# Listing an attention kernel's instruction order from estimated engine times

## The diff under test

The fixed pattern is replaced by a list scheduler inside `Plan`. It keeps an estimated clock for the two row halves of TensorE, for ScalarE and for VectorE, and for every bank the time at which its reader is through. At each step it looks at what could come next (a maximum, a projection piece, a score, a run of value steps), how long each would have to wait for its bank or operand by these estimates, and takes the first in a fixed order of preference that would not wait; if all would, the one that waits least. A change between products on row halves, value products and whole-array products costs `DRAIN + LOAD` in the estimate. Value steps are taken in runs of three (two and two for a unit's last four tiles), scores may be at most four tiles ahead of values, and turns are placed behind value runs. Maxima are counted for each row half apart, and the half is chosen by which is free first. The closing reductions of a unit's maxima become a step of their own, `collect`. Keys and queries that a unit needs must be through two units earlier, which `ensure` brings about. The instructions themselves, their shapes and counts, the banks and the buffers stay as they were.

```diff
--- before.py
+++ after.py
@@ -34,13 +34,14 @@
         self.L0, self.UNITS = B * UB, 2 * B * UB
         self.B, self.UB, self.QT, self.KT, self.NT, self.CT, self.NC = B, UB, QT, KT, NT, CT, NC
         self.NM, self.CHUNKS, self.LEAD, self.chunks_of_keys = NM, CHUNKS, LEAD, chunks_of_keys
-        self.max_turn, self.now, self.turns, self.slow = 0, 0, [], []
+        self.max_at, self.now, self.turns, self.slow = [0, 0], 0, [], []
         self.current, self.at, self.budget = None, 0, 0.0
 
-        ends = list(range(1, NT, 2))
-        if NT % 2:
-            ends[-1] = NT - 1
-        self.ends = ends
+        self.free, self.last, self.mode = [0.0, 0.0], 0.0, "whole"
+        self.vector_free = self.scalar_free = self.work_free = self.value_free = 0.0
+        self.ring_free, self.score_free, self.exp_end = [0.0] * RING, [0.0, 0.0], {}
+        self.emitted, self.finished, self.values_done, self.at_unit = set(), set(), 0, -1
 
 
...
+    def max_open(self, half, ahead):
+        unit = self.max_at[half] // (self.CHUNKS // 2)
+        return unit < self.UNITS and unit <= self.at_unit + ahead and ("turn q", unit) in self.emitted and \
+            unit - self.max_at[1 - half] // (self.CHUNKS // 2) < 2
+    def maximum(self, half):
+        each = self.CHUNKS // 2
+        unit, m = divmod(self.max_at[half], each)
+        self.max_at[half] += 1
+        bank = self.ring_turn % len(self.ring_owner)
+        self.enter("half", half, self.ring_free[bank])
+        end = self.spend(half, self.MAX)
+        self.ring("max", unit, half, m)
+        self.vector_free = max(self.vector_free, end + self.HOP) + self.REDUCE
+        self.ring_free[bank] = self.vector_free + self.HOP
+        if m == each - 1 and self.max_at[1 - half] >= self.max_at[half]:
+            self.step("collect", unit)
+            self.vector_free += 700
+            self.turns.append((self.vector_free + 300, "turn m", unit))
+    DRAIN, LOAD, HOP = 95, 107, 100
+    SCORE, MAX, EXP, REDUCE, VALUE = 213, 168, 560, 523, 427
+    TURN = {"turn q": 436, "turn m": 110, "turn o": 218, "turn att": 436, "turn x": 436, "turn mask": 436}
+    def enter(self, mode, half=None, earliest=0.0):
+        if self.mode != mode:
+            t = max(self.free) + self.DRAIN + self.LOAD
+            self.free, self.last, self.mode = [t, t], t, mode
+        if half is None:
+            t = max(max(self.free), earliest)
+            self.free, self.last = [t, t], t
+        else:
+            self.last = self.free[half] = max(self.free[half], self.last, earliest)
+    def spend(self, half, ns):
+        self.free[half] += ns
+        return self.free[half]
+    def begins(self, mode, half=None):
+        if self.mode != mode:
+            return max(self.free) + self.DRAIN + self.LOAD
+        return max(self.free) if half is None else max(self.free[half], self.last)
+    def turn(self, entry):
+        self.turns.remove(entry)
+        name, kind = entry[1:], entry[1]
+        bank = self.ring_turn % len(self.ring_owner)
+        self.enter("whole", None, max(entry[0], self.ring_free[bank]))
+        end = self.free[0] + self.TURN[kind]
+        self.free, self.last = [end, end], end
+        self.ring(*name)
+        if kind in ("turn att", "turn x"):
+            self.scalar_free = max(self.scalar_free, end + self.HOP) + 600
+            self.ring_free[bank] = self.scalar_free + self.HOP
+        else:
+            self.vector_free = max(self.vector_free, end + self.HOP) + 550
+            self.ring_free[bank] = self.vector_free + self.HOP
+        if kind == "turn o" and name[1] % self.UB == self.UB - 1:
+            z = name[1] // self.UB
+            self.step("bias att", z)
+            self.turns += [(self.vector_free + 800, "turn att", z, q) for q in range(self.QT)]
+    def ready_turns(self, at):
+        for entry in sorted(self.turns, key=lambda x: x[0]):
+            if entry[0] <= at and self.turn_allowed(entry):
+                self.turn(entry)
+    def turn_allowed(self, entry):
+        return entry[1] != "turn o" or not any(x[1] == "turn att" for x in self.turns)
+    def need(self, *name):
+        if name not in self.emitted:
+            self.turn(next(x for x in self.turns if x[1:] == name))
 
...
+    def last_unit(self, seq):
+        return self.UB * seq + self.UB - 1 if seq < self.B else self.L0 + 2 * (seq - self.B) + 1
...
+        kind, n = name[:2]
+        if kind == "v" and n >= 2 and self.values_done < self.NT * (self.last_unit(n - 2) + 1):
+            return False
+        if kind == "q" and n >= self.L0 // 2:
+            return ("turn x", n // 4 - self.B, self.QT - 1) in self.emitted
+        if kind == "o":
+            return ("turn att", n, self.QT - 1) in self.emitted
...
-    def background(self, part):
...
+    def choose(self):
+        if self.current is None:
+            choice = next((x for x in self.todo if self.ready(x)), None)
+            return choice[2] if choice else None
+        return self.current[2]
+    def work_wait(self):
+        if self.choose() is None:
+            return None
+        return max(0.0, self.work_free - self.begins("half")) if self.current is None else 0.0
+    def background(self):
+        if self.current is None:
+            choice = next(x for x in self.todo if self.ready(x))
+            self.todo.remove(choice)
+            self.current, self.at = choice, 0
+            self.enter("half", None, self.work_free)
+        name = self.current[2]
+        cost = self.COST[name[0]]
+        _, n, single = self.tiles_of(name)
+        self.enter("half" if self.at < 2 * n * self.KT else "whole")
+        end = self.free[0] + cost
+        self.free, self.last = [end, end], end
+        self.budget -= cost
+        self.at += 1
+        if self.piece(name, self.at - 1):
+            self.current = None
+            self.flush()
+    def ensure(self, *name):
+        while name not in self.finished:
             if self.current is None:
-                choice = next((x for x in self.todo if self.ready(x)), None)
-                if choice is None:
-                    self.budget = 0.0
-                    return
-                if self.budget < self.COST[choice[2][0]] / 2:
-                    return
-                self.todo.remove(choice)
-                self.current, self.at = choice, 0
-            cost = self.COST[self.current[2][0]]
-            if self.budget < cost / 2:
-                return
-            self.budget -= cost
-            self.at += 1
-            if self.piece(self.current[2], self.at - 1):
-                assert self.now <= self.current[0] + 2, (self.current, self.now)
-                self.current, self.stopped = None, True
-                self.flush()
+                entry = next(x for x in self.todo if x[2] == name)
+                assert self.ready(entry), (name, self.now)
+                self.todo.remove(entry)
+                self.todo.insert(0, entry)
+            self.background()
...
+    def enter_unit(self, u):
+        L0, UB, QT = self.L0, self.UB, self.QT
+        self.at_unit = u
+        if u + 2 < self.UNITS:
+            for g in range(self.NM // 2):
+                self.ensure("k", self.seq_of(u + 2), g)
+            self.step("stack", u + 2)
+            self.ensure("q", (u + 2) // 2)
+            self.turns.append((self.vector_free + 2000, "turn q", u + 2))
+        if u < L0 - UB and u % UB == 0:
+            self.step("load xt", u // UB + 1)
+        if u + 4 >= L0 and (u + 4) % UB == 0 and u + 4 < self.UNITS:
+            self.turns += [(self.vector_free, "turn x", (u + 4 - L0) // UB, q) for q in range(QT)]
+        for half in (1, 0):
+            while self.max_at[half] < self.CHUNKS // 2 * (u + 1):
+                self.maximum(half)
+        self.need("turn m", u)
+    def score(self, s, half):
+        u, i = divmod(s, self.NT)
+        n = 2 * s + half
+        self.enter("half", half, self.score_free[n % 2])
+        end = self.spend(half, self.SCORE)
+        self.step("score", u, i, half)
+        self.scalar_free = max(self.scalar_free, end + self.HOP) + self.EXP
+        self.score_free[n % 2] = self.scalar_free + self.HOP
+        self.exp_end[s, half] = self.scalar_free
+        self.budget += self.plan_rate() / 2
+    def burst(self, issued, at):
+        first = self.values_done
+        left = self.NT - first % self.NT
+        want = min(left, 2 if left == 4 else 3)
+        n = 0
+        while n < want and first + n < issued and self.exp_end[first + n, 1] + self.HOP <= at + self.VALUE * n:
+            n += 1
+        return n, want
+    def values(self, n):
+        first = self.values_done
+        u = first // self.NT
+        if first % self.NT == 0:
+            for g in range(len(self.groups)):
+                self.ensure("v", self.seq_of(u), g)
+        ready = max(self.exp_end[first, 1] + self.HOP, self.value_free if first % self.NT == 0 else 0.0)
+        self.enter("value", None, ready)
```

(149 more changed lines are left out.)

66 lines of the change are left out of this document (6 added, 60 removed).

## The computation

```python
def layer0(x, ctx):                       # x (4, 256, 512), ctx (4, 1601, 512)
    q = lora_linear(x, Wq, Aq, Bq)        # x @ W + 2 * (x @ A @ B), 32 heads of 16
    k = lora_linear(ctx, Wk, Ak, Bk)      # 8 heads, each used by 4 query heads
    v = lora_linear(ctx, Wv, Av, Bv)
    attn = softmax(q @ k.T / sqrt(16))    # per head, 256 x 1601
    return x + lora_linear(attn @ v, Wo, Ao, Bo)

def layer1(x, ctx, mask):
    Q, K, V = x @ Wq.T + bq, ctx @ Wk.T + bk, ctx @ Wv.T + bv     # 32 heads each
    attn = softmax(where(mask, Q @ K.T / sqrt(16), -inf))
    y = x + (attn @ V) @ Wo.T + bo
    return layernorm(y) * ln_g + ln_b
```

## Where the time went without the edit

| what | value |
|---|---|
| time, median of three | 1941.54 us |
| profiled execution, its time | 1943.69 us |
| profiled execution, its span | 1941.9 us |
| TensorE matmul (PE) busy | 1760.9 us, 91% |
| TensorE weight load (PEld) busy | 1114.8 us, 57% |
| VectorE (DVE) busy | 1268.2 us, 65% |
| ScalarE (ACT) busy | 994.1 us, 51% |
| GpSimd (POOL) busy | 186.8 us, 10% |
| mean granted TensorE clock | 0.968 of full |

### Profiler output for the unedited kernel

The page is one execution under the profiler, slowest core; times in us unless marked ns, Lnnn a source line. Parts: engine busy times, 40 slices in busy tenths (PEclk is TensorE's granted clock), DMA queues, the critical chain, the costliest instruction groups (busy, mean ns, idle before and its releaser), DMA issues.

```text
span 1941.9 us, 43752 instructions
## 1 busy us (share of the span) xinstructions
PE 1760.9 (91%) x18340; PEld 1114.8 (57%) x18340; DVE 1268.2 (65%) x2743; ACT 994.1 (51%) x1880; POOL 186.8 (10%) x268
## 2 busy tenths in 40 slices
PE   6699997999999999998999999999999899998985
PEld 3456544565555654554566566666666566665652
DVE  2566665666667777765755667767776677767751
ACT  0055554555555555554544555545555455555562
POOL 2010211001210001011101100001000100001001
PEclk8799998999999999998999999999999999999996
DMA  7911325113352222134242436323543235334300
GB/s 193 237 47 27 78 61 155 28 35 68 73 153 44 44 44 53 26 98 129 61 70 62 93 44 121 54 40 52 95 80 47 39 59 117 46 41 64 47 8 11
DMA packets 65029, 138.12 MB, mean 71 GB/s; under 512 B 12540, under 2 KB 49436, under 8 KB 64832
## 3 DMA queue, kind: packets, MB, share of 16 engines
q1 hardware_dynamic: 64832, 135.33, 34.4%
HBM read 97.84 MB, written 34.89 MB: 68 GB/s over the span
## 4 chain that ended last, share of the span: by engine, by line
PE 80%; DVE 6%; ACT 6%; issue 3%; DMA 3%; POOL 2%; SPq 1%; POOLq 0%; ACTq 0%
PE value L756 21%; PE work L664 11%; PE work L644 10%; PE score L733 9%; PE ring L713 8%; PE score L738 8%; DVE chunk_max L923 4%; PE work L689 4%; PE work L787 3%; ACT p_sb L822 3%; PE ring L701 2%; DMA q_stack<-few_rows 2%; ACT v_sb L844 1%; ACT full L833 1%; PE ring L766 1%
## 5 line engine op out<-in xcount | busy, mean ns | idle before, releaser
L822 ACT ACTIVATE p_sb<-score 124x512 f32<-124x512 f32 (+1 forms) x1664 | 904.9, 597 | 794.1 <-PE score L733 410.1
L923 DVE TENSOR_REDUCE chunk_max<-ring 128x1 f32<-128x402 f32 x2048 | 1065.7, 569 | 362.6 <-PE ring L713 354.2
L713 PE MATMUL ring<-k_stack,q_stack 64*128 64x402 f32 x2048 | 739.1, 426 | 58.3 <-DVE chunk_max L923 45.3
L756 PE MATMUL value<-p_sb,v_sb 124*32 124x256 f32 x6656 | 451.9, 394 | 0.0
L713 PEld LDWEIGHTS ring<-k_stack,q_stack 64*128 64x128 f32 x2048 | 353.5, 187 | 123.5 <-DVE chunk_max L923 97.1
L733 PE MATMUL score<-q_stack,k_stack 64*124 64x512 f32 (+1 forms) x832 | 321.9, 474 | 28.7 <-DMA q_stack<-few_rows 26.4
L738 PE MATMUL score<-q_stack,k_stack 64*124 64x256 f32 (+1 forms) x1664 | 309.7, 311 | 22.0 <-ACT p_sb L822 21.5
L738 PEld LDWEIGHTS score<-q_stack,k_stack 64*124 64x124 f32 (+1 forms) x1664 | 212.4, 184 | 119.4 <-ACT p_sb L822 62.2
L756 PEld LDWEIGHTS value<-p_sb,v_sb 124*32 124x32 f32 x6656 | 180.6, 111 | 169.4 <-issue 81.8
L644 PE MATMUL work<-ctx_sb,wk 64*128 64x402 f32 x1280 | 261.8, 512 | 17.4 <-DMA ctx_sb<-ctxT 7.0
L664 PE MATMUL work<-wv,ctx_sb 64*124 64x128 f32 x3840 | 264.2, 274 | 11.6 <-ACT v_sb L844 6.9
(11 more groups left out here) (67 smaller groups left out, 556.4 us busy)
## 6 DMA issues: line engine op xcount, KB each, us to landing
k_stack<-k_dram SPq DMA_DIRECT2D x288, 200.1 KB
k_dram<-k_parts SPq DMA_DIRECT2D x60, 402.0 KB, 2.8
ctx_sb<-ctxT SPq DMA_DIRECT2D x24, 992.0 KB, 6.7
k_dram<-k_parts SPq DMA_DIRECT2D x20, 395.0 KB, 2.6
q_stack<-few_rows SPq DMA_DIRECT2D x256, 2.0 KB
wq<-l_Wq SPq DMA_DIRECT2D x2, 1024.0 KB, 9.7
xt_sb<-xT SPq DMA_DIRECT2D x4, 512.0 KB, 11.0
wo<-l_Wo SPq DMA_DIRECT2D x2, 1024.0 KB, 7.2
```

What stands on the lines that cost most here:

```text
L713: engine.matmul(ring[bank_of["max", n]][:, 0:MW], q_stack[rows, u % 3, j, q * P:(q + 1) * P], k_stack[rows, 2 * (z % 3) + (u % 2 if u < L0 ...
L756: done = engine.matmul(value_bank[32 * j:32 * j + 32, 0:S], v_sb[0:tn, seq % 2, i, head * VW:head * VW + 32], p_sb[0:tn, (2 * n + j % 2) % ...
L822: engine.activation(p_sb[0:tn, n % PLACES, :], score_bank[n % 2][0:tn, :], ACT.Exp, scale=SCALE).then_inc(s_exp, 1)
L923: engine.tensor_reduce(chunk_max[:, u % 2, half, j * QT + q, c:c + 1], ring[bank_of["max", n]][:, 0:MW], AX.X, ALU.max).then_inc(s_taken[" ...
```

## Forecast, written ahead of the run

TensorE was taken to bound the kernel in the long middle; 22 us for fewer value runs and 33 us for half the waits made 55 us less, 1941.5 - 55 = 1886 us, with 8 in 10 between 1825 and 1960.

## Measured

New time over old: 0.9487, so faster.

The changed kernel took 1841.29 us (median of 4, 1835.54 to 1845.9). The kernel before, with a fourth execution added to its three, took 1939.82 us (median of 4). The ratio is 0.9487, 95% interval 0.9444 to 0.9529: 98.5 us or 5.1% less. In the later rounds the kernel before took 1944.04 to 1944.89 us (medians of 7 and 13). What a run of the old list saved is told against the kernel before of its own round.

What follows compares the result with a forecast made beforehand.

Steps and rivals of the forecast that it cites:

- TensorE bounds the kernel and that order alone can move it: Long middle of the span: PE busy 371.9 of 400 us, VectorE and ScalarE at 55 to 71%; only instruction order changes.
- two accounts, idle time and passages between kinds of product: TensorE from 200 to 1880 us: about 120 us idle, plus what it loses passing from one kind of product to another.
- Six value runs a unit become five, 64 fewer, 22 us: Value steps on TensorE: one run fewer per unit, 64 x 0.35 = 22 us less.
- the price: Cost of one value run beside its steps, about 0.35 us, read from run lengths and the pair of scores right behind.
- Half of 67 us of waits for the readers is saved, 33 us: TensorE's waits: 45.3 us of maxima for the reduction, 21.5 us of second-layer scores for the exponential; half counted, 33 us.
- the scheduler could issue single value steps and lose 67 us, a time of about 2005 us: Strongest opposing case: 3 value runs more per unit, 67 us more if no wait is saved; slower by over 1%: 0.22.

## Afterwards

### Why the prediction was right in direction and short in size

**The measured outcome and its main cause.** The kernel went from 1939.82 to 1841.29 us, 98.5 us less where 55 had been forecast. The main cause, as far as the runs show it, is where the projection products stand. The old list set them in blocks into 7 of a unit's 13 key tiles; the new one strews them over nearly all tiles, among single scores and maxima. Strewing them by hand in the old pattern, without any estimated time, took 1877.85 us, 66 us less than before. That is two thirds of the gain, or about half if some 15 us are set aside by which other waits, those of scores for small loads, happened to shrink. That strewing does the same inside the new list is argued: clumping the projections there was not tried. The strongest rival is that TensorE loses its time because its two readers are slow, VectorE's reduction of the maxima and ScalarE's exponential. It was tested by shortening both (the reduction from 569 to some 360 ns, the exponential from 597 to some 280 ns) under both orders: 1858.33 against 1764.36 us, a gap of 94 us where it had been 98.5. So slow readers don't make the gap. Waits for readers are not excluded as a part of it, since the old order's weight loads for the maxima still waited 70.6 us for the reduction, and the new order's 24.9.

**That TensorE bounds the kernel and that order alone can move it: right.** It is busy for 94% of the span now, at a clock no higher, and the span is 5% shorter.

**That time is won on two accounts, idle time and passages between kinds of product: this is the step that failed.** There is a third account, TensorE's busy time at the same work. It fell by 40.5 us with the same 18340 products, and fewer value runs, priced as forecast, can explain only 23 x 0.35 = 8 us of that. The prediction took busy time as fixed except for the runs. The products were no shorter when taken singly (6790 us in sum before, 6915 after), so more of them ran at once; either TensorE overlaps them better or waits between them that looked busy are gone. With both readers short the new order was 52.1 us less busy and 49.7 us less idle than the old. Taking the readers' estimated times out of the new scheduler made the opposite case: the same products were busy for 2022.6 us.

**Six value runs a unit become five, 64 fewer, 22 us: wrong in the count, and the price did not hold as it stood.** The new list has 361 runs against 384, since its scheduler falls back to a single value step 81 times; 23 runs at 0.35 us are 8 us. No run of a kernel confirms the price either. Going from threes to twos in the new list adds 69 runs, and the time fell by 14.7 us. There the waits of scores for small loads of the row maxima fell from 36.5 to 8.2 us, and with these set aside a run costs some 0.2 us, an estimate. Going from twos to threes in the old pattern takes 64 runs away and gave 68 us, of which 25 are again such waits; it also spreads the projection pieces over one tile more, and what each of the two gave was not isolated.

**Half of 67 us of waits for the readers is saved, 33 us: right in mechanism, too small.** The waits of maxima for the reduction fell from 45.3 to 9.7 us and those of second-layer scores for the exponential from 21.5 to 0.7, together 56 us. Other waits that weren't in the sum moved too: projections waiting for ScalarE fell from 25.4 to 3.8 us, and 17.0 us of value steps waiting for exponentials came new. In all, TensorE's idle time fell by 62.8 us. That the measured time lies in the range is in part luck: one term of the sum was too large, the other too small, and some 32 us of busy time (40.5 - 8) stood in neither.

**That the scheduler could issue single value steps and lose 67 us, a time of about 2005 us: half seen.** (1941.5 + 67 is 2009.) It does so 81 times, and the kernel still came out faster. But the danger that the estimates hold off is real and lies elsewhere: without the estimate of the reduction the new list took 1935.67 us, and without those of both readers 2230.84 us, though the projections were as strewn as in the changed kernel or more so. The maxima then come back to back and go at the pace of the reduction. So strewing alone is not enough: the maxima have to be spaced as well, which the old fixed pattern largely does by itself and this greedy list does only with the estimates.

**What stays open.** How much of the strewing's 66 us is fewer waits and how much is overlap inside TensorE: its trace shows 54.8 us less idle and 11.6 us less busy time, but busy time also hides waits, as the run without estimates showed. The remaining third of the gain, some 35 us, was not isolated; the choice of the row half, the projections started when their bank is free and 23 fewer runs are candidates. The two single edits of the old pattern, threes (68 us) and strewing (66 us), add up to more than the whole gain, so they overlap or the scheduler leaves something: with twos it is at 1826.6 us. Both edits took part of their gain from the small loads of the row maxima, whose waits were 26.9 us before, 36.5 in the changed kernel, 11.4 with the old pattern strewn and 1.5 with threes.

On TensorE's overlap, the Trainium skill, page "TensorE: Matmul & The Clock Gate", section "The mechanism" of its Part 3, says that a weight load overlaps a running matmul only when their row groups differ. The traces don't bear out the "only". The value products all use the same 124 rows and differ in their columns. In the kernel before, 16 weight loads of one value run were busy for 0.59 us from 917.43, and 16 products of that run for 1.07 us from 917.44, so loads ran beside products on the same rows, as far as modelled ends tell. Whether the row halves matter for the gain was not tested.

### What to carry to other kernels

Where one engine feeds several readers, strew its independent work in small pieces among the products that have readers, in every slot, before building a scheduler: an edit of two lines gave 66 us here, where the scheduler gave 98.5. In a greedy list, the time of each reader belongs in the estimate (without the reduction's nearly the whole gain was lost, 1935.67 against 1841.29 us). Don't read a busy time as fixed work, and don't price a burst by one row: a change from twos to threes came with 68 us less in one order and 14.7 us more in another.

### What was not expected of the hardware

Loads of 2 KB that bring a unit's row maxima (`q_stack<-few_rows`) held up TensorE for up to 9.3 us. In the kernel before, the chain shows one that took 7.73 us from 884.23; in the window around it the same queue had issued six `k_stack` loads of 200.1 KB and a weight load of 1024.0 KB, and the DMA engines were busy in nearly all of it. The changed kernel has one such case, 8.03 us from 823.11, again beside loads of that size. Most other loads of this kind on its chain took some 1.6 us, and TensorE waited 0.8 to 3.1 us for each. These waits sum to 36.5 us in 17 places in the changed kernel and to 8.2 us in six in the list with value runs of two, so some 28 us hang on when the small loads are issued, and only the one of 9.3 us on large loads around them. Moving them was not tried.

The products' busy time is elastic: 1720.4 to 2022.6 us for 18340 products of the same shapes, by order alone, at mean clocks of 0.959 and 0.948 of full. With both readers shortened it was 1649.6 us in the new order.
